# Half of the second experts' rows added on TensorE, by a diagonal of gates, while it turns the token sums

## The chip, the core and the metric

The kernel runs on one core of a Trainium2 chip. The metric is the device time of one execution in microseconds (us); the time of a kernel is the median of its runs.

## What is computed

Input x of shape (2, 256, 32, 32) goes through a convolutional attention block, then, as 2 x 1024 tokens of 256 channels, through an attention by autocorrelation and a mixture of experts. The change touches only the last sum of the mixture, where each token gets the outputs of its two experts, weighed by their gates, and the residual:

```python
def _L1_ffn_ref(x, Wg, bg, W1, b1, W2, b2):
    scores = jnp.einsum('bne,ex->bnx', x, Wg) + bg
    topk_vals, topk_idx = jax.lax.top_k(scores, TOP_K)      # TOP_K = 2 of 8 experts
    gates = jax.nn.softmax(topk_vals, axis=-1)
    h = jax.nn.gelu(jnp.einsum('bne,xeh->bnxh', x, W1) + b1, approximate=False)
    expert_out = jnp.einsum('bnxh,xhe->bnxe', h, W2) + b2
    onehot = jax.nn.one_hot(topk_idx, NUM_EXPERTS, dtype=x.dtype)
    combine = jnp.einsum('bnk,bnkx->bnx', gates, onehot)
    return jnp.einsum('bnx,bnxe->bne', combine, expert_out)

t = t + _L1_ffn_ref(_ln_t(t), ...)
x = _from_tokens(t, x)          # tokens x channels turned back to channels x pixels
```

## The kernel before

Each engine has its own program, and semaphores order them; nothing is scheduled by a planner. The stages follow one another: convolutional attention, attention by autocorrelation, routing, the expert loop, and the end.

*Expert loop.* The 4096 (token, expert) pairs are sorted by expert into 39 tiles of 128 rows (`TILES`). For every tile GpSimd gathers rows from DRAM (L528), TensorE turns them (`turn_gathered`, L1553), ScalarE takes the high half (L698) and VectorE the low half (L1152), TensorE makes the hidden layer (`hidden`, L1583: 18 matmuls in half precision), ScalarE applies gelu in three pieces (L707), TensorE multiplies by the second weights (`results`, L1595: three full-precision matmuls of 256 columns), VectorE adds the bias (L1159), and GpSimd scatters the rows to DRAM (L532), into one table for the first and one for the second expert of a token. On ScalarE the order is: high half of tile i, then gelu of tile i-1, then the high half of tile i+1. `keep_busy` (L1289) issues matmuls of 128x512 in half precision whose results nobody reads; the kernel uses it ahead of a few waits.

*The end.* There are 16 tiles of 128 tokens, taken in eight pairs q. When the scatters have landed, SyncE loads the rows of the first experts (8 loads of two token tiles each, into `tiles`), then those of the second experts (8 loads, into `work`), all at L453. VectorE (`combine`, L1161) adds gate times row into the token sums `tt`: 16 additions for the first experts (c = 0), a wait for the last of them, then 16 for the second experts (c = 1), each of which raises `combined`. TensorE waits for every one of these and turns the token tile by two transposes of 128x128 (L1716), four per pair, into one PSUM bank per pair. ScalarE copies each bank to SBUF (L713); the second half of pair 7 goes to bank 0 and is copied by VectorE (L1174). SyncE writes the output in five DMAs (L461), for pairs 0 and 1, 2 and 3, 4 and 5, 6, and 7, each as soon as its banks are copied. `gt[:, 2]` and `gt[:, 3]` hold the gates of the first and of the second expert; they are made before the loop. `inv32` is a table that the loop and the end do not use.

Of the kernel before, what the change touches and what calls it, by code (L numbers as in the profile page):

```python
# [8 lines left out]
ACT = mybir.ActivationFunctionType  # L9
# [6 lines left out]
P = 128  # L16
B = 2
C = 256
CC = C // P
# [13 lines left out]
TT = T // P  # L33
# [72 lines left out]
def conv_attn_moe_kernel(nc, g, out):  # L106
# [3 lines left out]
    with ExitStack() as ctx:  # L110
        def sb(name, shape, dt=F32):
            return ctx.enter_context(nc.sbuf_tensor(name, shape, dt))

        def sem(name):
            return ctx.enter_context(nc.semaphore(name))

        def view(region, at_kb, dims, dt):

            size = int(np.prod(dims)) * (2 if dt == F32 else 1)
            flat = region[:, int(at_kb * 512):int(at_kb * 512) + size]  # L120
            if dt == F32:
                flat = flat.bitcast(F32)
            names = "abc"[:len(dims)]
            return flat.rearrange(f"p ({' '.join(names)}) -> p {' '.join(names)}", **dict(zip(names[1:], dims[1:]))) \
                if len(dims) > 1 else flat
# [3 lines left out]
        ps = ctx.enter_context(nc.psum_tensor("ps", [P, 8, 512], F32))  # L129
# [9 lines left out]
        ident, blockdiag = const[:, 0:P], const[:, P:2 * P]  # L139
# [18 lines left out]
        def raw(which, chunk):  # L158
            return wraw[:, which, chunk * C:(chunk + 1) * C]
# [26 lines left out]
        inv32 = sb("inv_sb", [P, TAB])  # L186
# [92 lines left out]
        def taken_count(f):  # L279

            return sum(t == RING[f][0] for t, _, _ in RING[:f + 1])

        def high_count(f):
            return sum(hi for _, hi, _ in RING[:f + 1])
# [4 lines left out]
        def fills(name):  # L289
            return [f for f, (_, _, n) in enumerate(RING) if n == name]  # L290
# [22 lines left out]
        ACTV = nc.scalar.activation  # L313
        V, PL, PE = nc.vector, nc.gpsimd, nc.tensor
# [30 lines left out]
        gt = small_b[:, P:P + 4 * TT].rearrange("p (k j) -> p k j", k=4)  # L345
# [20 lines left out]
        psy = [ps[:, 4, 0:C], ps[:, 5, 0:C]]  # L366
        ygot = [view(tiles, 0, [TT, C], F32), view(work, 0, [TT, C], F32)]
        outT = view(l0, 32, [B * CC, N], F32)
        tt = t1.rearrange("p b j c -> p (b j) c")
        wg_in, ffn_in, b1_in, b2_in = sem("wg_in"), sem("ffn_in"), sem("b1_in"), sem("b2_in")  # L370
        stage_in, we_high, we_low = [sem(f"stage_in{i}") for i in range(3)], sem("we_high"), sem("we_low")
# [3 lines left out]
        gates_ready = sem("gates_ready")  # L375
# [8 lines left out]
        y_in = [[sem(f"y{c + 1}_in{q}") for q in range(8)] for c in range(2)]  # L384
        combined, out_turned, out_taken, last_taken = sem("combined"), sem("out_turned"), sem("out_taken"), sem("last_taken")

        def out_part(q):

            return outT[:, (q // 4) * CC:(q // 4 + 1) * CC, (q % 4) * 2 * P:(q % 4 + 1) * 2 * P]

        def out_bank(n):
            return ps[:, n, :].rearrange("p (k t) -> p k t", k=CC)
# [143 lines left out]
        def _(act):  # L536
# [87 lines left out]
            for n in range(B * NT):  # L624
# [13 lines left out]
                for half in range(2):  # L638
                    s = slice(half * HALF, (half + 1) * HALF)
# [3 lines left out]
                for half in range(2):  # L643
                    s = slice(half * HALF, (half + 1) * HALF)
# [48 lines left out]
            for i in range(TILES + 1):  # L693
                if i < TILES:
                    act.wait_ge(x_turned, i + 1)
                    if i >= 2:
                        act.wait_ge(hid_full, i - 1)
                    ACTV(xT[:, i % 2, 0, :], psx[i % 2], ACT.Identity).then_inc(x_high_made, 1)  # L698
                s = i - 1
                if s < 0:  # L700
                    continue
                expert = act.value_load(where[0:1, s:s + 1], min_val=0, max_val=E - 1)
                act.wait_ge(hid_full, s + 1)
                if s >= 3:
                    act.wait_ge(y_full, s - 2)
                for m in range(HC):
                    last = ACTV(hf[:, s % 3, m * P:(m + 1) * P], psh[s % 2][:, m * P:(m + 1) * P], ACT.Gelu,  # L707
                                bias=b1_sb[:, bass.ds(expert, 1), m])
                last.then_inc(gelu_done, 1)
            for q in range(8):  # L710
                act.wait_ge(out_turned, q + 1)
                ks = slice(0, 1 if q == 7 else CC)
                ACTV(out_part(q)[:, ks, :], out_bank(q)[:, ks, :], ACT.Identity).then_inc(out_taken, 1)  # L713
# [3 lines left out]
        def _(dve):  # L717
            steps = [0]

            def step(ins):  # L720

                steps[0] += 1
                ins.then_inc(v_step, 1)
                dve.wait_ge(v_step, steps[0])
# [436 lines left out]
            def combine():  # L1161

                for c in range(2):
                    for q in range(8):
                        dve.wait_ge(y_in[c][q], 16)
                        for j in (2 * q, 2 * q + 1):
                            last = V.scalar_tensor_tensor(out=tt[:, j, :], in0=ygot[c][:, j, :], scalar=gt[:, 2 + c, j:j + 1],
                                                          in1=tt[:, j, :], op0=ALU.mult, op1=ALU.add)
                            if c == 1:
                                last.then_inc(combined, 1)  # L1170
                    if c == 0:
                        step(last)
                dve.wait_ge(out_turned, 9)
                V.tensor_copy(out_part(7)[:, 1, :], out_bank(0)[:, 1, :]).then_inc(last_taken, 1)  # L1174

# [77 lines left out]
            for i in range(TILES + RESULT_LAG):  # L1253
                if i < TILES:
                    take_gathered(i)
                if 0 <= i - RESULT_LAG < TILES:
                    take_result(i - RESULT_LAG)
            combine()


        @block.tensor
        def _(pe):
            at = [0]

            def fill(name):

                f = at[0]
                at[0] += 1
                assert RING[f][2] == name
                if PHASE2 + 2 <= f < PHASE2 + 4:  # L1270
                    pe.wait_ge(s_exp, 2 * B * NT)
                elif PHASE2 + 4 <= f < PHASE2 + 8:
                    pe.wait_ge(sums_taken, (NT // 2) * B)
                elif before_in_bank(f) is not None:
                    wait_taken(pe, before_in_bank(f))
                return bank(f)
# [12 lines left out]
            def keep_busy(dst, n):  # L1289

                for _ in range(n):
                    PE.matmul(dst, qkvW[0][:, 0, 0:P], qkvW[0][:, 0, 0:512], start=True, stop=True)  # L1292
# [28 lines left out]
            dst = fill("wpT")  # L1321
            for m in range(CC):
                for o in range(CC):
                    last = PE.transpose(dst[:, m * C + o * P:m * C + (o + 1) * P], raw(WP, o)[:, m * P:(m + 1) * P], ident)
# [3 lines left out]
            dst = fill("A")  # L1328
            for m in range(CC):
                for o in range(CC):  # L1330
                    last = PE.matmul(dst[:, m * C:(m + 1) * C], raw(WQ, o)[:, m * P:(m + 1) * P], raw(WK, o), start=(o == 0), stop=(o == CC - 1))
# [4 lines left out]
            dst = fill("small")  # L1336
# [6 lines left out]
            for o in range(CC):  # L1343
                last = PE.matmul(dst[0:1, 8:8 + C], cols[:, BV, o:o + 1], wpT[:, o, :], start=(o == 0), stop=(o == CC - 1))
# [265 lines left out]
            dst = fill("UW")  # L1610
            for m in range(CC):
                for o in range(CC):
                    last = PE.matmul(dst[:, m * C:(m + 1) * C], raw(WV, o)[:, m * P:(m + 1) * P], wpT[:, o, :], start=(o == 0), stop=(o == CC - 1))
# [49 lines left out]
            dst = fill("rank")  # L1663
# [5 lines left out]
            dst = fill("perm")  # L1669
            keep_busy(dst, 24)  # L1670
            for q in range(2 * TT):
# [4 lines left out]
                c, j = q // TT, q % TT  # L1676
                last = PE.matmul(dst[:, c * TILES:(c + 1) * TILES], onehot_p[:, :, q], onehot_t[:, :, q], start=(j == 0), stop=(j == TT - 1))
# [9 lines left out]
            for i in range(TILES + RESULT_LAG):  # L1687
# [17 lines left out]
                    pass  # L1705
                for _ in second:
                    pass
            for q in range(8):
                for a in range(2):
                    pe.wait_ge(combined, 2 * q + a + 1)  # L1710
                    for m in range(CC):

                        apart = m == 1 and q == 7
                        if apart and a == 0:
                            pe.wait_ge(out_taken, 1)
                        last = PE.transpose(ps[:, 0 if apart else q, m * 2 * P + a * P:m * 2 * P + (a + 1) * P], tt[:, 2 * q + a, m * P:(m + 1) * P], ident)  # L1716
                        if a == 1 and m == 0 and q == 7:
                            last.then_inc(out_turned, 1)
                last.then_inc(out_turned, 1)
# [25 lines left out]
```

## Time and profile before

| | |
|---|---|
| median of 3 runs | 463.63 us (460.63 to 464.2) |
| the profiled execution | 458.82 us |
| its span, first to last instruction | 457.0 us |
| mean granted clock of TensorE | 0.956 |
| busy: TensorE, VectorE, ScalarE, GpSimd | 392.8, 256.9, 154.6, 145.1 us |

The page gives busy times for the whole span; an end of some 20 us hardly shows in them. For it the timeline, the chain of waits and tables by stretch are read. In these PE is TensorE's matmul, PEld its weight load, DVE VectorE, ACT ScalarE, POOL GpSimd, SP SyncE. Matmuls of a stream overlap: a group's time is its pace times the count, plus the drain of the last one, and the mean duration of one is longer than the pace. PEclk is the granted clock as a share of full speed (2.4 GHz); 0.5 is 1.2 GHz.

### The profile page before, as it was taken

The page shows a single profiled execution, that of the slowest core. Times are in us where ns is not written, and L with a number is a line of the kernel's source. Part 1 is how long each engine was busy: PE and PEld are TensorE (multiplying, and loading weights), DVE is VectorE, ACT ScalarE, POOL GpSimd, SP SyncE. Part 2 cuts the span into 40 slices and gives each one's busy share as a digit, 9 for nine tenths or more (in the row PEclk, how much of TensorE's full clock was granted, in tenths as well). Part 3 has the DMA queues.
Part 4 walks back from the last instruction along what each step waited for, and adds up shares of the span by engine and source line. Part 5 has one row for each costly group of instructions (what it writes and reads, how often), then busy time and mean ns, then how long its engine had stood idle before and what let it go on. Part 6 is the DMA issues. An engine that isn't in the chain of part 4 may idle for free.

```text
span 457.0 us, 7668 instructions
## 1 busy us (share of the span) xinstructions
PE 392.8 (86%) x2692; PEld 266.0 (58%) x2692; DVE 256.9 (56%) x651; ACT 154.6 (34%) x377; POOL 145.1 (32%) x139
## 2 busy tenths in 40 slices
PE   0899998999899799899999999596988988889905
PEld 0646675576566655564955554255866767667704
DVE  3558664579973389777479757861222222222255
ACT  1324665343533354563100003403333333334303
POOL 3204445225241132041000011043665656565400
PEclk9999999999999999999589999888999999999966
DMA  8910000000000081147000012211222222222187
GB/s 237 389 46 1 1 2 0 1 1 1 1 1 1 1 211 49 39 131 234 0 1 0 11 65 92 93 47 47 85 79 92 77 76 93 82 82 71 60 284 290
DMA packets 23333, 35.15 MB, mean 77 GB/s; under 512 B 7584, under 2 KB 16672, under 8 KB 22912
## 3 DMA queue, kind: packets, MB, share of 16 engines
q1 hardware_dynamic: 17168, 22.20, 14.4%
q0 software_dynamic: 3952, 10.37, 7.5%
q10 hardware_dynamic: 2176, 2.10, 1.4%
q8 instruction: 22, 0.36, 0.3%
q14 instruction: 15, 0.12, 0.1%
HBM read 25.35 MB, written 9.31 MB: 76 GB/s over the span
## 4 chain that ended last, share of the span: by engine, by line
PE 52%; DVE 18%; issue 10%; another core or an unknown queue 6%; DMA 4%; ACT 3%; POOL 3%; SPq 1%; DVEq 1%; ACTq 0%; POOLq 0%
PE ps L1286 18%; PE ps L1595 7%; PE ps L1583 5%; PE ps L1394 5%; PE ps L1501 4%; PE ps L1487 3%; DMA cols<-in_L_conv_bv_dram 2%; PE ps L1523 2%; POOL tiles L501 2%; PE ps L1292 2%; PE ps L1716 1%; DVE top_of L820 1%; ACT late L707 1%; DVE late L1152 1%
## 5 line engine op out<-in xcount | busy, mean ns | idle before, releaser
L1583 PE MATMUL ps<-late,l 128*128 128x128 f16 x702 | 65.3, 221 | 16.0 <-DVE late L1152 13.1
L1595 PE MATMUL ps<-l,late 128*128 x234 | 76.1, 411 | 0.0
L1583 PEld LDWEIGHTS ps<-late,l 128*128 x702 | 50.8, 99 | 37.8 <-DVE late L1152 16.7
L501 POOL TENSOR_TENSOR tiles<-tiles 128x512 f16<-128x512 f32 x32 | 38.3, 1216 | 87.5 <-ACT tiles L646 87.5
L707 ACT ACTIVATE late<-ps,b_sb 128x128 f32<-128x128 f32 x117 | 34.6, 369 | 80.2 <-remote 58.4
L532 POOL DMA_INDIRECT expert_rows_dram<-late,idx x39 | 38.4, 986 | 44.8 <-DVE late L1159 38.6
L1159 DVE TENSOR_TENSOR late<-ps,qk 128x256 f32<-128x256 f32 x39 | 16.6, 425 | 63.6 <-remote 34.3
L1394 PE MATMUL ps<-u_h,tiles 128*128 128x256 f16 x256 | 44.6, 273 | 5.5 <-DVE u_l L834 5.5
L528 POOL DMA_INDIRECT late<-token_rows_dram,idx x39 | 37.9, 971 | 27.8 <-DVE idx L1123 16.3
L1286 PE MATMUL ps<-l 128*128 128x512 f16 x192 | 44.2, 380 | 0.7 <-DVE l L733 0.7
L1595 PEld LDWEIGHTS ps<-l,late 128*128 128x128 f32 x234 | 36.3, 194 | 0.3
L1152 DVE TENSOR_TENSOR late<-ps,late 128x256 f16<-128x256 f32 x39 | 16.5, 423 | 32.7 <-issue 20.8
L1394 PE MATMUL ps<-u_l,tiles 128*128 128x256 f16 x128 | 34.9, 273 | 0.0
L489 POOL TENSOR_TENSOR trs<-trs,half_neg 128x8 f32<-128x8 f32 x4 | 6.5, 1636 | 86.4 <-DVE trs L853 86.3
L640 ACT ACTIVATE tiles<-ps,sm 128x512 f32<-128x512 f32 x32 | 21.7, 683 | 33.6 <-DVE sm L824 33.5
L1286 PE MATMUL ps<-qkvW_h,work 128*128 128x512 f16 (+1 forms) x128 | 30.5, 326 | 1.5 <-issue 1.5
L1286 PEld LDWEIGHTS ps<-l 128*128 128x128 f16 x192 | 17.6, 98 | 22.9 <-issue 2.8
L1394 PEld LDWEIGHTS ps<-u_h,tiles 128*128 128x128 f16 x256 | 25.1, 98 | 9.8 <-DVE u_l L834 6.4
L607 ACT ACTIVATE val<-t,trs 128x256 f32<-128x256 f32 x16 | 8.1, 589 | 64.4 <-DVE trs L866 64.4
L820 DVE TENSOR_REDUCE top_of<-ps 128x1 f32<-128x512 f32 x32 | 21.5, 688 | 10.9 <-PE ps L1286 9.1
L1292 PE MATMUL ps<-qkvW_h 128*128 128x512 f16 x88 | 24.9, 445 | 0.0
L1286 PE MATMUL ps<-qkvW_l,work 128*128 128x512 f16 (+1 forms) x64 | 20.8, 326 | 0.0
(291 smaller groups left out, 681.2 us busy)
## 6 DMA issues: line engine op xcount, KB each, us to landing
l<-in_L_ffn_W_dram SPq DMA_DIRECT2D x8, 384.0 KB, 5.9
prep<-in_L_ffn_W_dram SPq DMA_DIRECT2D x6, 384.0 KB, 3.6
l<-in_x_dram SPq DMA_DIRECT2D x4, 512.0 KB, 8.7
token_rows_dram<-val SPq DMA_DIRECT2D x2, 1024.0 KB, 3.9
tiles<-expert_rows_dram SPq DMA_DIRECT2D x8, 256.0 KB, 4.6
work<-expert_rows_dram SPq DMA_DIRECT2D x8, 256.0 KB, 6.7
inv_sb<-in_inv_f_dram SPq DMA_DIRECT2D x1, 1536.0 KB, 15.2
out_dram<-l SPq DMA_DIRECT2D x3, 512.0 KB, 2.8
```

What stands on the lines that cost most here:

```text
L501: PL.tensor_tensor(Pt[1][:, n % 2, s], prob[:, n % 2, s], Pt[0][:, n % 2, s], ALU.subtract).then_inc(p_low, 1)
L528: pool.indirect_dma_start(gx[:, i % 6, :], None, xrows, bass.IndirectOffsetOnAxis(idx[:, 0, i:i + 1], 0)).then_inc(gathered[i % 6], 16)
L532: pool.indirect_dma_start(yrows, bass.IndirectOffsetOnAxis(idx[:, 1, s:s + 1], 0), ysb[:, s % 4, :], None).then_inc(scattered[s % 4], 16)
L640: ACTV(prob[:, n % 2, s], psS[:, s], ACT.Exp, bias=sm[:, 2, n:n + 1], accum_out=part[:, half, n:n + 1]).then_inc(s_exp, 1)
L707: last = ACTV(hf[:, s % 3, m * P:(m + 1) * P], psh[s % 2][:, m * P:(m + 1) * P], ACT.Gelu, bias=b1_sb[:, bass.ds(expert, 1), m])
L820: last = V.reduce_max(top_of[:, half, n:n + 1], psS[:, half * HALF:(half + 1) * HALF], AX_X)
L1152: V.tensor_tensor(xT[:, s % 2, 1, :], psx[s % 2], xT[:, s % 2, 0, :], ALU.subtract).then_inc(x_taken, 1)
L1286: last = PE.matmul(dst, lhs, rhs, start=(n == 0), stop=(n == len(seq) - 1))
L1292: PE.matmul(dst, qkvW[0][:, 0, 0:P], qkvW[0][:, 0, 0:512], start=True, stop=True)
L1394: last = PE.matmul(psV[:, j, :], Pt[l][:, n % 2, j * P:(j + 1) * P], u[r][:, n % 2, :], start=False, stop=(i == NT - 1), skip_group_check= ...
L1583: last = PE.matmul(psh[s % 2][:, m * P:(m + 1) * P], weight_in(s, l, k, m), xT[:, s % 2, r, k * P:(k + 1) * P], start=(n == 0), stop=(n == ...
L1595: last = PE.matmul(psy[s % 2], hf[:, s % 3, m * P:(m + 1) * P], weight_out(s, m), start=(m == 0), stop=(m == HC - 1))
```

## The change

The eight pairs are split. For pairs 0 to 3 VectorE no longer adds the second experts' rows. TensorE does it while it turns the sums: for each 128x128 block it transposes the sum of residual and first expert into PSUM and then, into the same place and without clearing it, multiplies the second expert's rows (as the stationary operand) by a 128x128 diagonal matrix of their gates, which turns and weighs them in one full-precision matmul. The eight diagonals (one per token tile) are made by ScalarE in the expert loop, behind the gelu of steps 4 to 11, from the identity and a gate per partition; they lie in `inv32`. Pairs 4 to 7 are done as before, but their second-round additions are now VectorE's first ones of that round. VectorE raises `first_added` with each first-round addition, which TensorE waits for, and waits for all 16 where it waited for the last. Behind the loop TensorE waits for the diagonals, issues 34 matmuls of `keep_busy` on bank 7, and turns pairs 0 to 3, each as soon as its second load has landed, then pairs 4 to 7.

```diff
@@ names
+        TURNED_PAIRS = (0, 1, 2, 3)
+        diagonal = inv32[:, 0:2 * len(TURNED_PAIRS) * P].rearrange("p (n t) -> p n t", t=P)
+        diagonal_ready, first_added = sem("diagonal_ready"), sem("first_added")
@@ ScalarE, expert loop, behind the gelu of step s
                 last.then_inc(gelu_done, 1)
+                if s == 4:
+                    act.wait_ge(gates_ready, 1)
+                if 4 <= s < 4 + 2 * len(TURNED_PAIRS):
+                    j = 2 * TURNED_PAIRS[(s - 4) // 2] + s % 2
+                    ACTV(diagonal[:, s - 4, :], ident, ACT.Identity, scale=gt[:, 3, j:j + 1]).then_inc(diagonal_ready, 1)
@@ VectorE, combine
                 for c in range(2):
                     for q in range(8):
+                        if c == 1 and q in TURNED_PAIRS:
+                            continue
                         dve.wait_ge(y_in[c][q], 16)
                         for j in (2 * q, 2 * q + 1):
                             last = V.scalar_tensor_tensor(...)
                             if c == 1:
                                 last.then_inc(combined, 1)
+                            else:
+                                last.then_inc(first_added, 1)
                     if c == 0:
-                        step(last)
+                        dve.wait_ge(first_added, TT)
@@ TensorE, behind the loop
-            for q in range(8):
+            def turned_sums(q):
+                pe.wait_ge(first_added, 2 * q + 2)
+                pe.wait_ge(y_in[1][q], 16)
+                for m in range(CC):
+                    for a in range(2):
+                        j, n = 2 * q + a, 2 * TURNED_PAIRS.index(q) + a
+                        dst = ps[:, q, m * 2 * P + a * P:m * 2 * P + (a + 1) * P]
+                        PE.matmul(dst, tt[:, j, m * P:(m + 1) * P], ident, is_transpose=True, start=True, stop=False, skip_group_check=True)
+                        last = PE.matmul(dst, ygot[1][:, j, m * P:(m + 1) * P], diagonal[:, n, :], start=False, stop=True, skip_group_check=True)
+                last.then_inc(out_turned, 1)
+
+            pe.wait_ge(diagonal_ready, 2 * len(TURNED_PAIRS))
+            keep_busy(ps[:, 7, :], 34)
+            for q in TURNED_PAIRS:
+                turned_sums(q)
+            for q in range(len(TURNED_PAIRS), 8):
                 for a in range(2):
-                    pe.wait_ge(combined, 2 * q + a + 1)
+                    pe.wait_ge(combined, 2 * (q - len(TURNED_PAIRS)) + a + 1)
```

## Rows read from the trace of the kernel before

**Rows 1.** The page: granted clock by slice, and the group of L1595.
```profile
PEclk9999999999999999999589999888999999999966
...
L1595 PE MATMUL ps<-l,late 128*128 x234 | 76.1, 411 | 0.0
```

**Rows 2.** Chain of waits, from 430 us: start, duration, what.
```profile
436.93 5.12 DMA tiles<-expert_rows_dram
...
445.91 6.39 PE ps L1716 x32
...
452.32 0.42 DVE l L1174
```

**Rows 3.** Timeline from 430 us: start, duration, engine, line, operation, count, idle before.
```profile
438.21 3.46 DVE L1167 SCALAR_TENSOR_TENSOR t<-tiles,u_l,t 128x256 f32<-128x256 f32 x8 [4.53 <-DMA tiles<-expert_rows_dram]
...
442.08 3.26 DVE L1167 SCALAR_TENSOR_TENSOR t<-tiles,u_l,t 128x256 f32<-128x256 f32 x8 [0.41 <-DMA tiles<-expert_rows_dram]
445.37 6.42 DVE L1167 SCALAR_TENSOR_TENSOR t<-work,u_l,t 128x256 f32<-128x256 f32 x16
...
445.91 6.37 PE L1716 MATMUL ps<-const,t 128*128 128x128 f32 x32 [12.81 <-DVE t L1167]
```

**Rows 4.** Timeline of ScalarE from 430 us: first and last of five even steps.
```profile
447.07 0.60 ACT L713 ACTIVATE l<-ps 128x512 f32<-128x512 f32 x1 [15.59 <-PE ps L1716]
...
450.48 2.12 ACT L713 ACTIVATE l<-ps 128x512 f32<-128x512 f32 x4 [0.26 <-PE ps L1716]
```

**Rows 5.** Table by stretch: length, PE busy (count), granted clock, DMA share, GB/s.
```profile
434.00:438.00 4.00, 0.00 (x0) 0.89 0.56 162
438.00:450.00 12.00, 4.09 (x19) 0.50 0.93 335
450.00:454.00 4.00, 2.29 (x15) 0.91 0.90 335
```

**Rows 6.** Timeline of TensorE around three idle stretches.
```profile
283.69 1.67 PE L1292 MATMUL ps<-qkvW_h 128*128 128x512 f16 x7
290.56 0.29 PE L1666 MATMUL ps<-work,uT 128*128 128x128 f16 x1 [5.19 <-DVE work L1091]
...
313.92 0.40 PE L1583 MATMUL ps<-late,l 128*128 128x128 f16 x4 [4.12 <-DVE late L1152]
...
430.29 2.81 PE L1595 MATMUL ps<-l,late 128*128 x12
```

**Rows 7.** Table by stretch, TensorE, behind the first two idle stretches.
```profile
290.00:294.00 4.00, 3.44 (x11) 0.57 0.63 262
314.00:318.00 4.00, 4.00 (x23) 0.57 0.04 9
```

**Rows 8.** Line L453, first and fifth load of the second experts' rows.
```profile
L453 SPq DMA_DIRECT2D work<-expert_rows_dram x1: 320/320/320, 438.9 to 438.9; - x1
...
DMA to landing us min/median/max: 6.2/6.2/6.2
...
L453 SPq DMA_DIRECT2D work<-expert_rows_dram x1: 531/531/531, 441.3 to 441.3; - x1
...
DMA to landing us min/median/max: 6.6/6.6/6.6
```

**Rows 9.** Timeline of TensorE: 32 transposes at full clock.
```profile
203.01 3.66 PE L1512 MATMUL ps<-const,t 128*128 128x128 f32 x32
```

**Rows 10.** Table by stretch, TensorE within L1523 (weights 128x128, 8 columns).
```profile
216.00:218.00 2.00, 2.00 (x20) 1.00 0.00 0
```

**Rows 11.** Line L461, the last output DMA.
```profile
L461 SPq DMA_DIRECT2D out_dram<-l x1: 387/387/387, 453.2 to 453.2; - x1
```

**Rows 12.** Timeline of the expert loop, around 332 us.
```profile
331.45 0.89 ACT L707 ACTIVATE late<-ps,b_sb 128x128 f32<-128x128 f32 x3 [3.86 <-remote]
...
333.13 0.40 PE L1583 MATMUL ps<-late,l 128*128 128x128 f16 x4 [0.85 <-DVE late L1152]
```

**Rows 13.** Groups of ScalarE: total and mean of one, SBUF to SBUF.
```profile
L607 ACT ACTIVATE val<-t,trs 128x256 f32<-128x256 f32 x16 | 8.1, 589 | 64.4 <-DVE trs L866 64.4
```

**Rows 14.** Table by stretch, TensorE in the middle of the expert loop.
```profile
330.00:414.00 84.00, 72.62 (x671) 1.00 0.26 83
```

## The prediction

> **What bounds the kernel now.** I first read the page: its chain of waits shows which engines carry the end, and its slices show the granted clock; the profiled execution spans 457.0 us and took 458.82, so 1.8 us lie outside the span. The reader should see in the clock's line that TensorE runs at full speed nearly everywhere, with short dips in the middle, and that the last two slices, 434 to 457 us, are the longest stretch at a low clock [rows 1]. The change touches two places, so two stretches matter.
>
> The first is the end, from 433 us on. The chain in order of time shows it [rows 2]: the loads of the first experts' rows, additions, then 32 transposes of L1716 from 445.91 on, and VectorE's copy of the last bank. In the timeline VectorE runs from 442.08 to 451.79 without a gap [rows 3]. TensorE has nothing to do for 12.81 us and then keeps step. The chain names TensorE, but which of the two sets the pace? ScalarE's copies answer: five of them start at even steps from 447.07 to 450.48 [rows 4], so a pair of tiles takes 3.41/4 = 0.853 us. VectorE needs (6.42 - 0.48)/15 = 0.396 us for an addition (0.48 being one by itself), 0.79 us for a pair [rows 3]. Four transposes at 0.213 us are 0.853 us: TensorE at its low clock is the slower by a hair. So VectorE's additions and TensorE's transposes are nearly balanced before the change; taking work from the first and giving more to the second can help only if TensorE is fast.
>
> **TensorE's clock there.** The granted clock is 0.89 in 434 to 438, 0.50 in 438 to 450 and 0.91 in 450 to 454 [rows 5]. From full speed (2.4 GHz) and half (1.2 GHz) the fall lies at 438 - 4 x 0.11/0.5 = 437.1, 4.0 us after the last matmul of L1595 (430.29 + 2.81) [rows 6], and the rise at 450 + 4 x 0.09/0.5 = 450.7, 4.8 us after the transposes began. Two other idle stretches tell the same [rows 6, 7]: TensorE was idle for 5.19 us before 290.56 and for 4.12 us before 313.92, and in the 4 us from 290 and from 314 the mean clock was 0.57, so 4 x 0.43/0.5 = 3.4 us of each were low. That puts the rise 2.9 to 3.4 us behind the first restart and 3.5 to 4.1 behind the second. After each of the three the clock was low, until 2.9 to 4.8 us after TensorE had restarted.
>
> **The change part by part.**
>
> 1. *VectorE*: eight of 32 additions go, 8 x 0.396 = 3.2 us. What is left of the second round is pairs 4 to 7. It ends its first round at 445.34 as before, but its next operand is now the fifth load of the second experts' rows, issued at 441.3 and landed 6.6 us later, at 447.9 (the first: 438.95 + 6.2 = 445.15; at their step of 0.6 us the last lands at about 449.8) [rows 8]. So VectorE waits 2.6 us, then adds pair 4 from 447.9 to 448.7, and so on by 0.79 us, which gives 451.1 for pair 7, against 445.37 + 6.42 = 451.8. The gain on this engine is 0.7 us, not 3.2: the rest turns into a wait for DMA.
>
> 2. *TensorE, new work*. A transpose of this shape is one record, L1512 gives its pace at full clock: (3.66 - 0.27)/31 = 0.109 us [rows 9], half of the 0.213 above; I use 0.107. A full-precision matmul is two records here: L1595 has 234 for 39 x 3 matmuls [rows 1]. What does a record of 128 columns cost? No row has it. Below: its weight load, from L1523 with only 8 columns, 20 in 2.00 us, 0.100 us [rows 10]. Above: the 256-column records of L1595, 12 in 2.81 us, 0.22 us without the last one's drain [rows 6]. A record of 256 columns is bound by streaming, so 128 stream in about 0.107; loading hides behind it, as it does for the transposes. I take 0.107 us per record, 0.213 at the low clock; the upper bound would add 32 x 0.113 = 3.6 us to the end, and is kept for the range. A pair then costs 4 transposes and 4 x 2 records, 12 x 0.107 = 1.28 us (2.56 low), against 0.43 (0.85).
>
> In all 16 transposes + 32 records + 16 transposes = 64 records: 6.85 us at full clock, 13.7 at half. They cannot start before 445.15, when the first load of the second rows lands; the two first-round additions that they need are done by then. At full clock TensorE ends at 445.15 + 6.85 + 0.27 drain = 452.3. Before, it ended at 445.91 + 6.37 = 452.3 [rows 3]. Even at full clock nothing is won.
>
> 3. *The 34 matmuls on bank 7*. They use idle time. The same matmul took, 7 in 1.67 us, (1.67 - 0.38)/6 = 0.215 us [rows 6], so 34 take 7.3 us, from 433.0 to 440.3. The first real work comes at 445.15: still 4.8 us of idle time, between the 4.12 and 5.19 of [rows 6], after both of which the clock was low. So the likeliest is a low clock at the restart, up again 2.9 to 4.8 us later; I take 3.8. This halves the speed for 3.8 us and costs 1.9: TensorE ends at 454.2.
>
> 4. *ScalarE at the end*. Its copies have a pitch of about 0.58 us where they queue (the last four, one of them half, take 2.12 us) [rows 4]. Once TensorE is at full clock it turns pairs 4 to 7 at 0.43 us each, and ScalarE falls behind. The bank of pair 3 is full at 454.2 - 4 x 0.43 = 452.5; one copy more and the 2.12 us of the last four give 455.2. Before it was 452.6, with VectorE's copy done at 452.74 [rows 2] and the last output issued at 453.2, 3.8 us before the span's end [rows 11]. After: 455.2 + 0.5 = 455.7. The end moves by +2.5 us.
>
> 5. *The eight diagonals*. ScalarE makes them behind the gelus of steps 4 to 11, roughly 321 to 345 us, ahead of the next high half (L698). One of 128x128 costs between 0.26 us (three gelus of that shape in 0.89, one of them 0.37: two more in 0.52) and 0.59 us (L607, 128x256 from SBUF) [rows 12, 13]; I take 0.35, nearer to the equal shape. Mostly ScalarE is idle. But now and then it stands for about 4 us (3.86 before 331.45), and then the order gelu, high half, low half (L1152) releases TensorE, which had waited 0.85 us for it at 333.13 [rows 12]; the same pattern returns 6.5 us later. A diagonal sits in the middle of this order. Some three such places in eight steps by 0.35 us: +1.0 us. Bounds: 0, if whatever holds ScalarE there sets the rhythm, and 8 x 0.59 = 4.7.
>
> 6. The semaphore per addition in place of one step, and the diagonals' wait, cost nothing: the semaphore counts ride on additions that run anyway, and TensorE's two new waits are covered by the load that lands last; without this cover each would cost what VectorE is late with the first-round additions, whose first half is done at 438.21 + 3.46 = 441.7 [rows 3].
>
> Sum: 2.5 + 1.0 = +3.5 us. On the profiled execution's own time, 458.82 + 3.5 = 462.3. The median of the three runs is 463.63, 4.8 above it, so I forecast 463.63 + 3.5 = 467.1, +0.75%.
>
> **The rivals.**
>
> *A, the forecast*: TensorE becomes the bound of the end with some 4 us at low clock; +3.5, 467.1. Chance 0.45.
>
> *B, the filler holds the clock*: TensorE at full speed from 445.15; last bank 452.3, ScalarE's copies until 453.3, +0.6; with the diagonals +1.6, 465.2. For it: the idle stretch shrinks from 12.81 to 4.8 us. Against: [rows 6]. Chance 0.20.
>
> *C, the clock stays low to the end*: 64 x 0.213 = 13.7, end of TensorE 459.2, last issue about 460.1, +6.9; with the diagonals +7.9, 471.5. It decides from some 6 us of low clock after the restart on (0.6 + 6/2 + 1.0 = 4.6). For it: transposes are half of the records. Against: the clock did rise at 450.7 with nothing but transposes since 445.91 [rows 3, 5]. The Trainium skill (TensorE: Matmul & The Clock Gate, Part 4: PE-mode transpose) says that transposes do not count as busy for the clock in the way matmuls do; by that rule the mixed pairs would be slower to bring the clock back, which is this rival. The trace disagrees with it at 450.7. Chance 0.12.
>
> *D, the loop is stretched*: every second diagonal and what it delays through the gather and scatter order cost about 4 us in place of 1; +6.5, 470.1. For it: the loop is already stop and go there. Chance 0.12.
>
> *E, faster*: the shifted order of ScalarE breaks the stop and go. TensorE is idle for 84.0 - 72.6 = 11.4 us from 330 to 414 [rows 14]; for a gain of over 1% in sum with A it would have to win back 4.6 + 2.5 = 7.1 of them (459.0 or less). The end itself cannot give it: the last load lands at 449.8 and its additions end at 451.1, 0.7 us at most. Chance 0.07. The remaining 0.04 is for what I do not see.
>
> **How the numbers follow.** About 1% (4.6 us) is what a measurement of this kernel can tell from no change. Within 1% lie B and most of A: 0.60. Slower: C, D and A's upper part: 0.33. Faster: 0.07. The range takes B at the lower end, less 3.2 us for the runs' own spread (460.63 to 464.2), 462.0, and C at the upper, 471.5, which also holds A with the upper bound of step 2 (470.7).
>
> **What would show it.** In the changed profile: VectorE idle before its second round with a DMA as releaser, of about 2.6 us; L1167 with 24 additions; 34 more records of L1292, between 433 and 440.3; the granted clock low in some 444 to 449; 12 records in 2.56 or 1.28 us for a pair (a record of 0.15 or more would make step 2 wrong, and the end 1 to 3 us later); ScalarE's last copies at 0.58 us pitch behind each other; the last output issued near 455.7 plus the loop's delay; TensorE's idle time before L1583 larger in 321 to 345. A full clock at the restart would be B; a last output before 453.2, counted from the last scatter, would refute the whole.

## The result and the profile after

| | before | after |
|---|---|---|
| median of 17 runs | 461.35 us (459.94 to 464.2) | 465.88 us (462.36 to 467.19) |
| ratio of the runs, 95% interval | | 1.0084 (1.0060 to 1.0108), +3.9 us (2.8 to 5.0) |
| span of the profiled execution | 457.0 us | 464.1 us |
| mean granted clock | 0.956 | 0.959 |

The forecast was +3.5 us, 467.1 us, from a median of three runs that turned out 2.3 us above the median of 17. The changed kernel is slower by 0.8%, with an interval from 0.6 to 1.1%.

The two spans differ by 7.1 us, more than the times do. Three marks in the timeline split this: the first gather of the expert loop (before 302.23, after 304.83), the last scatter's issue (433.96 and 437.24) and the end. The first 2.6 us arise ahead of the first gather, where the programs do not differ. TensorE's clock did differ there: in the profile of before it was low from 218.6 to 232.3 us, in that of the changed kernel from 156.7 to 160.1 and from 218.2 to 235.2. Whether that makes up the whole 2.6 us is not shown. 0.7 us arise in the loop; 3.8 us behind the last scatter (23.04 and 26.86 us). Below, *tail* is the time from the issue of the last scatter to the end of the span, and *restart* TensorE's first real work in it.

The timeline of the end, changed kernel (start, duration, engine, line, operation; answers to [rows 3] and [rows 4]):

```profile
436.22 7.50 PE L1305 MATMUL ps<-qkvW_h 128*128 128x512 f16 x34
...
437.24 0.97 POOL L536 DMA_INDIRECT expert_rows_dram<-late,idx  x1 [0.33 <-issue]
...
441.51 5.90 DVE L1178 SCALAR_TENSOR_TENSOR t<-tiles,u_l,t 128x256 f32<-128x256 f32 x14 [4.54 <-DMA tiles<-expert_rows_dram]
...
449.18 0.45 PE L1730 MATMUL ps<-const,t 128*128 128x128 f32 x1 [5.45 <-DMA work<-expert_rows_dram]
449.42 0.64 PE L1731 MATMUL ps<-inv_sb,work 128*128 128x128 f32 x2
...
451.86 3.25 DVE L1178 SCALAR_TENSOR_TENSOR t<-work,u_l,t 128x256 f32<-128x256 f32 x8 [2.57 <-DMA work<-expert_rows_dram]
...
456.68 1.91 PE L1746 MATMUL ps<-const,t 128*128 128x128 f32 x16
456.88 2.34 ACT L722 ACTIVATE l<-ps 128x512 f32<-128x512 f32 x5 [0.73 <-PE ps L1731]
```

VectorE now waits 2.57 us for the fifth load and ends its additions at 455.1, 3.5 us ahead of TensorE's end (458.59). TensorE works from 449.18 to 458.59 without a gap, 9.4 us in place of 6.4. It is the bound of the end, as experiments 2 and 5 test. The table by stretch shows its clock (length, PE busy and count, granted clock, DMA share, GB/s; answers to [rows 5]):

```profile
442.00:446.00 4.00, 1.72 (x8) 1.00 1.03 371
446.00:450.00 4.00, 0.82 (x4) 0.61 1.01 330
450.00:454.00 4.00, 4.00 (x22) 0.54 0.53 201
454.00:458.00 4.00, 4.00 (x39) 1.00 0.37 135
```

The clock was low for 4 x 0.39/0.5 = 3.1 us of the second stretch and 3.7 of the third, so it fell at 446.9, 3.2 us after the last filler matmul, and rose at 453.7, 4.5 us after the restart. A stretch of 4 us holds 22 records at a clock that is low nearly throughout, and 39 at the full one.

The chain of waits, in order of time, prices the new records: at the low clock, then at the full one.

```profile
449.18 0.45 PE ps L1730
449.62 0.43 PE ps L1731 x2
450.05 0.21 PE ps L1730
...
454.29 0.22 PE ps L1731 x2
454.51 0.11 PE ps L1730
```

A gate matmul is two records of 0.215 or 0.11 us, a transpose one of 0.21 or 0.11.

### The profile page after: what moved, and what is told of

Read it like the earlier page. It is cut to its first block, busy times and chain, and to the rows that moved or that the text cites. A ratio compares the mean times of both kernels' runs of the same rounds, so it can differ in the third digit from the quotient of the medians.

```text
span 464.1 us, 7804 instructions
## 1 busy us (share of the span) xinstructions
PE 405.8 (87%) x2758; PEld 275.4 (59%) x2758; DVE 253.7 (55%) x643; ACT 156.2 (34%) x385; POOL 145.2 (31%) x139
## 4 chain that ended last, share of the span: by engine, by line
PE 48%; DVE 17%; issue 11%; another core or an unknown queue 8%; ACT 4%; DMA 4%; POOL 3%; SPq 2%; DVEq 1%; ACTq 1%; POOLq 0%
PE ps L1299 18%; PE ps L1407 5%; PE ps L1608 4%; PE ps L1514 4%; PE ps L1596 3%; PE ps L1500 3%; PE ps L1536 2%; DMA cols<-in_L_conv_bv_dram 2%; POOL tiles L505 2%; PE ps L1305 2%; DMA work<-expert_rows_dram 1%; DVE top_of L829 1%; DVE late L1161 1%; DVE late L1168 1%
## 5 line engine op out<-in xcount | busy, mean ns | idle before, releaser
L1407 PE MATMUL ps<-u_h,tiles 128*128 128x256 f16 x256 | 45.8, 277 | 5.5 <-DVE u_l L843 5.5
L1305 PE MATMUL ps<-qkvW_h 128*128 128x512 f16 x122 | 32.5, 429 | 0.0
L1299 PEld LDWEIGHTS ps<-l 128*128 128x128 f16 x192 | 17.6, 98 | 22.9 <-issue 2.8
L1305 PEld LDWEIGHTS ps<-qkvW_h 128*128 128x128 f16 x122 | 12.8, 108 | 16.6 <-issue 6.3
```

Of the source, the lines that this page charges most:

```text
L1299: last = PE.matmul(dst, lhs, rhs, start=(n == 0), stop=(n == len(seq) - 1))
L1407: last = PE.matmul(psV[:, j, :], Pt[l][:, n % 2, j * P:(j + 1) * P], u[r][:, n % 2, :], start=False, stop=(i == NT - 1), skip_group_check= ...
```

## Experiments

Each was timed against the kernel before on its own chip: experiments 1 to 4 on one chip, 5 to 8 on a second, 9 to 11 on a third. Differences in us are the ratio's, taken of 461 to 463 us. The tails are from one profile each, and hold the chance in the landing of the loads; what is counted from the restart on holds less of it.

**1. The diagonals alone, in the kernel before.**

```diff
+                if s == 4:
+                    act.wait_ge(gates_ready, 1)
+                if 4 <= s < 4 + 2 * len(TURNED_PAIRS):
+                    j = 2 * TURNED_PAIRS[(s - 4) // 2] + s % 2
+                    ACTV(diagonal[:, s - 4, :], ident, ACT.Identity, scale=gt[:, 3, j:j + 1]).then_inc(diagonal_ready, 1)
```

> The kernel before with the eight diagonals made by ScalarE in the expert loop and nothing else; nobody uses them. Theory (prediction, step 5): each sits ahead of a high half that TensorE waits for, so +1.0 us (0.7 us is what the profile after shows from the first gather to the last scatter). Rival, absorbed: the loop's rhythm is set elsewhere, 0 to +0.3 us. Rival D, stretched loop: +4 us.

Ratio 1.0008 (0.9984 to 1.0032), +0.4 us (-0.7 to +1.5). A loop longer by four us is excluded; zero is not, and neither is the 1.0 us of the prediction. The local delay is there. ScalarE in the changed kernel, at the stop that answers to [rows 12]:

```profile
334.15 0.88 ACT L711 ACTIVATE late<-ps,b_sb 128x128 f32<-128x128 f32 x3 [3.63 <-remote]
334.92 0.41 ACT L718 ACTIVATE inv_sb<-const,u_l 128x128 f32<-128x128 f32 x1
335.21 0.39 ACT L702 ACTIVATE late<-ps 128x256 f16<-128x256 f32 x1
```

and TensorE behind it:

```profile
336.11 0.40 PE L1596 MATMUL ps<-late,l 128*128 128x128 f16 x4 [1.02 <-DVE late L1161]
```

From the gelu's start to TensorE's it is 1.96 us, against 1.68 before: the diagonal sits in this chain with its pitch of 0.29 us, and TensorE waited 1.02 us in place of 0.85.

The profiles show the loop itself, from the issue of the first gather to that of the last scatter. Without diagonals in it, it is 131.65 to 131.74 us in four of them (before, experiments 4, 10 and 11); with them 131.88 to 132.53 us in five (changed kernel, experiments 1, 2, 3 and 9). On the chip of experiments 5 to 8 it is longer, 133.66 and 134.14 us without (6 and 7), 134.03 and 135.09 us with them (5 and 8). So the diagonals cost the loop some 0.1 to 0.9 us, a size that the times can't tell from nothing.

**2. A longer filler: 56 matmuls in place of 34.**

```diff
-            keep_busy(ps[:, 7, :], 34)
+            keep_busy(ps[:, 7, :], 56)
```

> The changed kernel with 56 in place of 34 filler matmuls, about 12.0 us in place of 7.3, so that TensorE idles about 1 us in place of 5.45 before its first real work. Theory (the low clock costs the end): the granted clock stays 1.00 through the restart, the low 4.5 us vanish, and the end comes 2.2 us sooner than in the changed kernel: +1.6 us against the kernel before in place of +3.9. Rival (the load that lands last and ScalarE's copies set the end whatever the clock): less than 0.5 us gained, +3.5 us or more against the kernel before.

Ratio 1.0054 (1.0026 to 1.0083), +2.5 us. In its table by stretch the clock holds:

```profile
446.00:448.00 2.00, 1.46 (x13) 1.00 1.06 408
448.00:450.00 2.00, 2.00 (x21) 1.00 0.73 275
```

and the timeline:

```profile
433.46 12.25 PE L1305 MATMUL ps<-qkvW_h 128*128 128x512 f16 x56
...
446.54 0.30 PE L1730 MATMUL ps<-const,t 128*128 128x128 f32 x1 [0.83 <-DMA work<-expert_rows_dram]
...
451.88 1.91 PE L1746 MATMUL ps<-const,t 128*128 128x128 f32 x16
```

The 48 records of the four pairs now take 5.34 us, 0.111 each; in the changed kernel 7.50. From restart to end it is 12.86 us in place of 14.92, the tail 24.92 in place of 26.86. In the times the gain is 1.4 us by the two ratios, whose intervals overlap; in the profile it is 2.1. The theory on the clock holds in the profile; in the times the gain is about a third less than expected, and overlapping intervals do not show it.

**3. No filler.**

```diff
-            keep_busy(ps[:, 7, :], 34)
```

> The changed kernel without the 34 filler matmuls. Theory: with 34 the clock was low at the restart anyway, so nothing changes, within 0.7 us of the changed kernel (+3.2 to +4.6 us against the kernel before), idle time of TensorE some 13 us. Rival (the filler shortens the low time behind the restart or warms something): 1 to 3 us slower than the changed kernel. Rival (the filler itself disturbs the loads): 0.7 us or more faster.

Ratio 1.0066 (1.0031 to 1.0102), +3.0 us; not told apart from the changed kernel's +3.9. TensorE idles 12.81 us, the clock is 0.50 at the restart:

```profile
446.00:448.00 2.00, 0.32 (x2) 0.50 1.03 389
...
452.00:454.00 2.00, 2.00 (x14) 0.69 0.00 0
```

It rose at 453.2, 5.6 us behind the restart at 447.68, and restart to end is 15.52 us. With 34 filler matmuls it was 14.92. So the 34 buy nothing that the times can show: the stretch behind them still lets the clock fall.

**4. The diagonals behind the loop.**

```diff
-                if s == 4:
-                    act.wait_ge(gates_ready, 1)
-                if 4 <= s < 4 + 2 * len(TURNED_PAIRS):
-                    ...
+            act.wait_ge(gates_ready, 1)
+            for n in range(2 * len(TURNED_PAIRS)):
+                j = 2 * TURNED_PAIRS[n // 2] + n % 2
+                ACTV(diagonal[:, n, :], ident, ACT.Identity, scale=gt[:, 3, j:j + 1]).then_inc(diagonal_ready, 1)
@@ TensorE
-            pe.wait_ge(diagonal_ready, 2 * len(TURNED_PAIRS))
             keep_busy(ps[:, 7, :], 34)
+            pe.wait_ge(diagonal_ready, 2 * len(TURNED_PAIRS))
```

> The changed kernel with the eight diagonals made by ScalarE behind the loop, where it has nothing to do for over 10 us; TensorE waits for them behind its filler. Theory: the loop gets back what the diagonals cost in it, 0.7 to 1.0 us faster than the changed kernel, about +3.0 us against the kernel before. Rival, absorbed: no difference, +3.9 us.

Ratio 1.0117 (1.0079 to 1.0154), +5.4 us (3.6 to 7.1): not faster than the changed kernel. I expected 0.7 to 1.0 us of gain; this missed in the times. The loop did give 0.76 us back in the profile, 131.65 us in place of 132.41. The tail lost 0.90 us, 27.76 in place of 26.86: the restart came 12.47 us behind the last scatter in place of 11.94, with 5.99 us idle ahead of it, and from there to the end it is 15.29 us in place of 14.92. Why the end is longer is not shown.

**5. Without the gate matmuls.** This kernel has 56 filler matmuls and leaves the second experts' rows of pairs 0 to 3 out of the sum.

```diff
-                        PE.matmul(dst, tt[:, j, m * P:(m + 1) * P], ident, is_transpose=True, start=True, stop=False, skip_group_check=True)
-                        last = PE.matmul(dst, ygot[1][:, j, m * P:(m + 1) * P], diagonal[:, n, :], start=False, stop=True, skip_group_check=True)
+                        last = PE.transpose(dst, tt[:, j, m * P:(m + 1) * P], ident)
```

> The changed kernel with 56 filler matmuls and without the 16 matmuls by the diagonals (32 records): the second experts' rows of pairs 0 to 3 are left out of the sum. Theory (TensorE's new records set the end): without them TensorE only follows VectorE, whose eight second-round additions end about 18.0 us behind the last scatter's issue; the tail from that scatter to the end of the span falls from 24.9 us (56 filler matmuls, with them) to about 22.7, and the time by 2.2 us to 0.5 us less than the kernel before. Rival (the loads and the output DMAs set the end): the tail stays within 0.5 us of 24.9.

Ratio 0.9985 (0.9955 to 1.0014), -0.7 us (-2.1 to +0.6); tail 22.00 us, 2.9 below that of experiment 2. Of this 0.8 us is the first load, which landed sooner here (restart 11.23 us behind the last scatter in place of 12.06). From the restart to the end it is 10.77 us in place of 12.86, 2.1 less; experiment 8, on the same chip and with the gate matmuls, has 12.80.

```profile
451.93 2.66 PE L1730 MATMUL ps<-const,t 128*128 128x128 f32 x16
...
454.59 3.25 DVE L1178 SCALAR_TENSOR_TENSOR t<-work,u_l,t 128x256 f32<-128x256 f32 x8 [2.70 <-DMA work<-expert_rows_dram]
455.13 3.21 PE L1745 MATMUL ps<-const,t 128*128 128x128 f32 x16 [0.55 <-DVE t L1178]
```

Now TensorE waits for VectorE, and VectorE for its load. The 32 records are what sets the end in experiment 2. This is also the ceiling of the idea, all of VectorE's relief with none of TensorE's cost: 1.0 us in the tail, and in the times nothing that is clear of zero, where eight additions had taken 3.2. VectorE waits 2.70 us for the load. Experiment 6, the kernel before with the same filler and on the same chip, has a tail of 22.94 us and a time of -1.4 us: against it the whole relief is 0.9 us in the tail and no gain in the times.

**6. The filler in the kernel before.**

```diff
+            keep_busy(ps[:, 7, :], 56)
             for q in range(8):
                 for a in range(2):
                     pe.wait_ge(combined, 2 * q + a + 1)
```

> The kernel before with 56 filler matmuls between the loop and the transposes, nothing else. Theory: at the low clock four transposes take 0.853 us and VectorE's two additions 0.79, so holding the clock is worth 8 x 0.06 = 0.5 us at most, between 0 and -0.5 us; the steps of ScalarE's copies fall from 0.853 to 0.79 us. Rival (the low clock costs the kernel before as much as the changed one): -1.5 us or more.

Ratio 0.9970 (0.9941 to 1.0000), -1.4 us (-2.7 to 0.0). Against the step of 0.853 us in [rows 4], ScalarE's copies now have VectorE's:

```profile
453.03 0.60 ACT L713 ACTIVATE l<-ps 128x512 f32<-128x512 f32 x1 [15.56 <-PE ps L1717]
453.81 0.60 ACT L713 ACTIVATE l<-ps 128x512 f32<-128x512 f32 x1 [0.19 <-PE ps L1717]
```

Restart to end is 10.75 us in place of 11.09, the tail 22.94 in place of 23.04. Two transposes per 0.40 us of VectorE hide nearly whole at the low clock as well: in the profiles the kernel before loses 0.3 us by it, the changed one 2.1 us. The times do not decide this: -1.4 us is nearer to the rival's -1.5 than to the theory's -0.5, and the interval holds both. With the filler on both sides, experiment 2 lies 3.9 us above this one, as the changed kernel lies above the kernel before; that the low clock weighs more on the changed kernel rests on the profiles.

**7. Two pairs instead of four**, with 56 filler matmuls and four diagonals behind the loop.

```diff
-        TURNED_PAIRS = (0, 1, 2, 3)
+        TURNED_PAIRS = (0, 1)
```

> The changed kernel with pairs 0 and 1 alone added on TensorE, 56 filler matmuls, and the four diagonals made behind the loop. Theory (the split was too large for TensorE, and VectorE's gain is capped by the loads): two pairs take 2 x 1.33 us from 12.1 us behind the last scatter's issue, VectorE's 12 additions run from 13.2 to 18.0, TensorE follows them, the tail is 22.6 to 23.0 us, and the time within -1.0 and +0.3 us of the kernel before. Rival (any gate matmul at the end costs more than it saves): +1 us or more.

Ratio 1.0018 (0.9990 to 1.0047), +0.8 us (-0.5 to +2.2); tail 23.02 us, as before the change.

```profile
449.48 0.30 PE L1729 MATMUL ps<-const,t 128*128 128x128 f32 x1 [0.27 <-DVE t L1177]
...
450.83 4.84 DVE L1177 SCALAR_TENSOR_TENSOR t<-work,u_l,t 128x256 f32<-128x256 f32 x12 [1.39 <-DMA work<-expert_rows_dram]
...
452.17 3.99 PE L1745 MATMUL ps<-const,t 128*128 128x128 f32 x24
```

The extra tail of four pairs is gone, in the times with overlapping intervals, and there is still no gain that the times can show: of four additions taken from VectorE (1.6 us), 1.39 turn into a wait for the third load.

**8. VectorE copies the bank of pair 5**, with 56 filler matmuls.

```diff
-            for q in range(8):
+            for q in (0, 1, 2, 3, 4, 6, 7):
                 act.wait_ge(out_turned, q + 1)
@@ VectorE
+                dve.wait_ge(out_turned, 6)
+                V.tensor_copy(out_part(5)[:, :, :], out_bank(5)[:, :, :]).then_inc(five_taken, 1)
@@ SyncE
-                sp.wait_ge(out_taken, 1 + pairs[-1])
+                sp.wait_ge(out_taken, 1 + pairs[-1] - (pairs[-1] >= 5))
+                if pairs[-1] == 5:
+                    sp.wait_ge(five_taken, 1)
```

> The changed kernel with 56 filler matmuls, and the bank of pair 5 copied by VectorE in place of ScalarE. Theory (behind a fast TensorE, ScalarE's queue of copies at 0.58 us sets the last output): the last copies end 0.4 to 0.6 us sooner than with 56 filler matmuls alone, tail 24.4 in place of 24.9 us, time +2.1 us against the kernel before. Rival (the output DMAs' own time sets the end): no difference in the tail.

Ratio 1.0026 (0.9997 to 1.0056), +1.2 us; tail 24.41 us as expected, but for another reason. The first load happened to land sooner, so TensorE restarted 11.61 us behind the last scatter in place of 12.06. From restart to end it is 12.80 us, against 12.86 of experiment 2. Restart to the end of the last copies fell only from 7.88 to 7.73 us:

```profile
455.33 0.69 DVE L1190 COPY l<-ps 128x512 f32<-128x512 f32 x1 [0.52 <-PE ps L1751]
455.76 0.87 ACT L725 ACTIVATE l<-ps 128x512 f32<-128x512 f32 x2 [0.22 <-PE ps L1751]
456.20 0.42 DVE L1192 COPY l<-ps 128x256 f32<-128x256 f32 x1 [0.18 <-PE ps L1751]
```

ScalarE's queue of copies is worth 0.15 us here, and the end got 0.06. The theory missed.

**9. 45 filler matmuls** (experiment 2's edit with 45).

> The changed kernel with 45 in place of 34 filler matmuls (9.7 us; TensorE then idles about 3 us before its first real work, in place of 5.45 with 34 and 0.83 with 56). Theory (the clock falls after idle stretches of 4 us and more, as in all four profiles that had them): the clock is 1.00 at the restart and the tail from the last scatter's issue to the end is about 24.9 us, as with 56. Rival (a stretch of 3 us is enough for the fall): clock 0.5 for some us behind the restart, tail 26.5 us or more.

Ratio 1.0071 (1.0035 to 1.0107), +3.3 us; tail 24.50, restart to end 12.85 us. The idle stretch was 2.81 us and the clock held in this profile:

```profile
446.75 0.30 PE L1730 MATMUL ps<-const,t 128*128 128x128 f32 x1 [2.81 <-DMA work<-expert_rows_dram]
```

```profile
446.00:448.00 2.00, 1.25 (x12) 1.00 1.05 402
```

The profile is that of the theory. The time is not: it lies no nearer to experiment 2's +2.5 than to the changed kernel's +3.9. The timed runs have no trace, but each has the mean granted clock of its whole span. In five of the ten it is 0.969 or 0.970, as in this profile, with a median time of 463.1 us; in the other five it is 0.952 to 0.964, with a median of 464.7. In experiments 2 and 10 one run of twelve lies below 0.965. The low stretch of the changed kernel's end, 446.9 to 453.7 us, would lower the mean by 0.007. So the clock probably fell in the idle stretch of about half of these runs; the mean does not say where it was low.

The same profile shows that an idle stretch as short can end low. TensorE stands still for 2.66 us up to 155.27, in code that all these kernels share. The clock behind it, in the profile of before and in this one:

```profile
155.00:159.00 4.00, 3.33 (x28) 1.00 0.00 0
```

```profile
155.00:159.00 4.00, 3.73 (x20) 0.57 0.00 0
```

In ten of the thirteen profiles the clock fell there, in three (before, experiments 2 and 8) it did not. The theory's 4 us are no limit.

**10. 56 filler matmuls and the diagonals behind the loop** (the edits of 2 and 4).

> The changed kernel with 56 filler matmuls and the diagonals made behind the loop. Theory (the diagonals cost nothing in the loop that can be measured, as alone in the kernel before): the same as with 56 filler matmuls, +2.5 us against the kernel before, tail 24.9. Rival (the prediction's step 5): 1.0 us less, +1.5 us.

Ratio 1.0041 (1.0012 to 1.0069), +1.9 us; tail 24.84. Against experiment 2's 1.0054 this is 0.6 us less, with wide overlap; in the profiles the loop is 0.64 us shorter, 131.65 in place of 132.29. Experiment 4 gave 1.5 us more in the times for the same move. The times of the two together show no gain that has a sign.

**11. One pair**, otherwise as 7, with `TURNED_PAIRS = (0,)`.

> Pair 0 alone added on TensorE, 56 filler matmuls, its two diagonals made behind the loop. Theory (VectorE's additions and the loads set the end once TensorE's share is small; only the length of VectorE's chain counts): VectorE waits under 1 us for the second load and then makes 14 additions in 5.6 us, tail 22.4 to 22.9 us, time -0.8 to 0 us against the kernel before. Rival (the gate matmuls have a cost of their own at the end): tail 23.2 us or more.

Ratio 1.0003 (0.9969 to 1.0036), +0.1 us; tail 22.94 us. VectorE waited 0.87 us for the second load and 0.35 us once more for the last:

```profile
450.43 4.84 DVE L1177 SCALAR_TENSOR_TENSOR t<-work,u_l,t 128x256 f32<-128x256 f32 x12 [0.87 <-DMA work<-expert_rows_dram]
...
455.62 0.88 DVE L1177 SCALAR_TENSOR_TENSOR t<-work,u_l,t 128x256 f32<-128x256 f32 x2 [0.35 <-DMA work<-expert_rows_dram]
```

With four, two and one pair on TensorE at a full clock the tails are 24.9, 23.0 and 22.9 us; with none, 22.9 (experiment 6).

## Why the prediction was right or wrong

The direction, the size and the place were right: +3.5 us forecast, +3.9 measured (2.8 to 5.0), "within 1%" as the likeliest outcome. That the sum came out within 0.4 us is in part luck: the end was given too little, and the loop probably too much. The mechanism of the end, VectorE waiting for its load and TensorE bound at a low clock, is as forecast.

1. *VectorE: a gain of 0.7 us, the rest a wait for DMA.* The wait is right, forecast as 2.6 us and measured as 2.57. The gain depends on the profile that it is taken from: VectorE's additions ended 17.87 us behind the last scatter, against 17.83 in the profile of before, whose loads landed sooner, and 18.61 in that of the diagonals alone, a gain of nothing or of 0.7 us. Experiment 5 puts the whole relief at 1.0 us in the tail.

2. *TensorE: 0.107 us per record, 64 records, nothing won even at full clock.* Right but for a few per cent: 0.111 at full clock, 0.213 at half. Experiment 2 holds the clock and is still 2.5 us slower than the kernel before; experiment 5 takes the records away, and from the restart to the end it is 2.1 us less.

3. *The filler's 34 matmuls do not hold the clock.* Right: the stretch behind them was forecast as 4.8 us and was 5.45, the clock was low for 4.5 us behind the restart (3.8 forecast). In the profiles of experiments 2 and 9 a longer filler holds it; experiment 3 shows that the 34 are not told apart from none. The length of the stretch alone does not decide it, though: experiment 9 has one of 2.66 us with a low clock behind it and one of 2.81 us with the full clock. Rival B is what experiment 2 is, and with +2.5 us it stands 0.9 above the +1.6 that B was given.

4. *The end moves by +2.5 us.* Too small: the tail grew by 3.8 us. Worked out on the same mark, the last scatter, 0.75 us of the missing 1.3 is the first load of the second rows, which landed later than in the profile of before (TensorE restarted 11.94 us behind the scatter, where I had taken 11.19); 0.45 us is the first 48 records, which took 7.50 us in place of 7.05 (3.8 us at the low clock, the rest at 0.107); and 0.4 is the last output, from its issue at 459.9 to the end 4.2 us in place of 3.8. The remainder, some 0.3 us, has the other sign: ScalarE's last copies took 2.34 us where I had given 2.70. The first is probably chance rather than the change: the kernel before with the diagonals alone has it too. Its VectorE began the second round 12.19 us behind the scatter and its tail is 23.68 us. Against that profile the change costs 3.2.

   Within this step the sentence "ScalarE falls behind" was true, but weighed too much: experiment 8 shows that an unloaded ScalarE ends the copies 0.15 us sooner.

5. *The diagonals: +1.0 us.* Too large, as far as the profiles show. The delay at one stop is as given (0.29 us against 0.35). The loop is 0.7 us longer in the changed kernel's profile, 0.15 us longer with the diagonals alone, and 0.76 and 0.64 us shorter where they are made behind it (experiments 4 and 10). The times can't show a term of this size: alone it is +0.4 us with an interval from -0.7 to +1.5. So the sum was nearly right because the end was given 0.7 to 1.3 us too little, by the profile taken as its base, and the loop some tenths too much. How much of each stop the loop swallows is not shown, nor what ScalarE waits for there.

One reading of the page was wrong: the end is not the longest stretch at a low clock. From 218.6 to 232.3 us the clock was low for 13.7 us, as long as the 13.6 us from 437.1 to 450.7. Nothing in the sum rests on it.

*Rivals.* C (low to the end) did not happen: the clock rose 4.5 us after the restart, and 5.6 us after it in experiment 3, with nothing on TensorE but transposes and gate matmuls. With transposes alone it had taken 4.8 us [rows 5]. So here too the trace does not bear out the rule of the Trainium skill (TensorE: Matmul & The Clock Gate, Part 4: PE-mode transpose) that C weighs, though with two records of gate matmuls to each transpose it is a weaker test of it than the rise at 450.7. D is excluded by experiment 1. E did not happen.

## What to carry to other kernels

Before work is moved off an engine, ask what it waits for next: VectorE was freed of 3.2 us and waited 2.57 of them for the next load, so the move could win 1 us at the very most, and even without its cost on TensorE no gain showed in the times. The engine that takes the work must have room at the clock that it will really have there: 32 short full-precision records made this end 2.1 us longer at the full clock, and a clock that fell in the wait another 2.1. A filler that ends long before the wait does bought nothing that could be measured; one that reaches to within 1 us of its end held the clock in the profiles, and in the kernel before it was worth 0.3 us in the profile, since the low clock was hidden behind VectorE.

## What the runs showed of the hardware that I had not expected

The same 256 KB load landed 6.2 us after its issue in the profile of before and 6.8 us in that of the changed kernel, which shifts all that follows. In the eleven experiments the restart lay between 11.2 and 12.7 us behind the last scatter. Such a shift is as large as most of the effects here, and a single profile is read from the restart on, not from the start of the span.

An idle stretch of TensorE can end low or not at nearly the same length. The 2.66 or 2.67 us ahead of some 155 to 159 us were followed by a clock of 0.50 in ten profiles of thirteen and by 1.00 in three; the 2.81 us in experiment 9 were followed by 1.00.

The last output DMA's issue took SyncE 0.82 us in the changed kernel, where the first took 0.39.
